# Segment sum of a graph layer: the last 15 edge steps loaded with one 12 KB row per partition, their ids turned on VectorE

### What is the reference?

```python
agg = jax.ops.segment_sum(edge_attr, dst, num_segments=6250)      # edge_attr 200000 x 128, dst sorted
h = jnp.concatenate([x, agg, u[batch]], axis=1)                   # batch is all zero: one row of u
h = jax.nn.relu(h @ W1 + b1)
x = _layernorm(x + h @ W2 + b2, axis=-1)
```

### What was edited?

From step 50 (`TALL`) to step 64 each partition loads its 24 edges of a step as one row of 12 KB. The 24 edges of a row then follow each other in `dst` order, and 64 partitions x 24 edges = 1,536 edges share one span of 32 nodes, with one base id. The ids of these steps are no longer turned by TensorE before step 0: in lap 3 VectorE makes four 32-row transposes and two copies into `edge_node`. Before step 0 there are two more small operations on the base ids and one more comparison, and the small matmuls for the rows of the spans become eight instead of four. The work of levels 1 and 2 in each step is the same.

```diff
+TALL = 10 * LAP
+TURN = 3
+    edge_tall = edge_attr[rest:edges, :].rearrange("(s p r) f -> s p (r f)", p=P, r=RUNS)
-    dst_first = dst[rest:rest + STEP].rearrange("(b p r) -> p b r", b=GROUPS, r=WIDE)
+    dst_first = dst[rest:rest + STEP].rearrange("(p r) -> p r", r=RUNS)
+        def tall_ids_home(part):
+            return edge_node[part, held - 1:TALL - 1:-1, :, :].rearrange("p s c r -> p (c r) s")
...
             def load(t):
-                if t >= DENSE:
+                if t >= TALL:
+                    sp.dma_start(slots[:, t % SLOTS, :, :].rearrange("p c x -> p (c x)"), edge_tall[steps - 1 - t]).then_inc(edges_in[t % SLOTS], 16)
+                elif t >= DENSE:
                     sp.dma_start(slots[:, t % SLOTS, :, :].rearrange("p (b c) x -> p b (c x)", b=GROUPS), edge_wide[steps - 1 - t]).then_inc(edges_in[t % SLOTS], 16)
...
-                A.activation(ids_home(k, held - 1, DENSE - 1), by_steps(wide_ids_ps[k]), ACT.Copy).then_inc(wide_ids_copied, 1)
+                A.activation(ids_home(k, TALL - 1, DENSE - 1), by_steps(wide_ids_ps[k][:, :, tall_parts:]), ACT.Copy).then_inc(wide_ids_copied, 1)
...
+            V.tensor_scalar(tall[:, :], part[:, :], float(tall_parts), None, ALU.is_lt)
...
-            then(V.tensor_tensor(fall[:, :], two[:, :, 0], two[:, :, 1], ALU.subtract))
-            then(V.scalar_tensor_tensor(two[:, :, 1], fall[:, :], dense[:, 0:1], two[:, :, 1], ALU.mult, ALU.add))
+            then(V.tensor_tensor(fall[:, :], low[:, 0:1].broadcast_to([P, SHARE * HALVES]), low[:, :], ALU.subtract))
+            then(V.scalar_tensor_tensor(low[:, :], fall[:, :], tall[:, 0:1], low[:, :], ALU.mult, ALU.add))
+            then(V.tensor_tensor(halved[:, :], two[:, :, 0], two[:, :, 1], ALU.subtract))
+            then(V.scalar_tensor_tensor(two[:, :, 1], halved[:, :], dense[:, 0:1], two[:, :, 1], ALU.mult, ALU.add))
...
+            def turn_tall_ids():
+                of = dst_local[0:SPAN, :, :].rearrange("s w e -> s (w e)").rearrange("s (p r) -> s r p", r=RUNS)
+                for k in range(TILES):
+                    b = k % GROUPS
+                    done = V.transpose(tall_ids[k * SPAN:(k + 1) * SPAN, :, :], of[:, :, b * SPAN:(b + 1) * SPAN])
+                then(done)
+                for g in range(GROUPS):
+                    part = slice(g * HALF, (g + 1) * HALF)
+                    done = V.tensor_copy(tall_ids_home(part), tall_ids[part, :, g:tall_parts:GROUPS])
+                then(done)
...
                         if j == 2:
                             residual(lap - 1, lap - 1)
+                            with dve.If(lap == TURN):
+                                turn_tall_ids()
...
-                    done = T.matmul(row_ps[g * held:(g + 1) * held, h, :], row_src[:, h, :, :].rearrange("p c j -> p (c j)"), ident[:, g::GROUPS],
-                                    start=True, stop=True, tile_position=(0, g * held))
+                    part = slice(g * HALF, (g + 1) * HALF)
+                    T.matmul(row_ps[part, h, 0:tall_steps], row_src[:, 0, :, :].rearrange("p c j -> p (c j)"), ident[:, h:tall_parts:GROUPS],
+                             start=True, stop=True, tile_position=(0, g * HALF))
+                    done = T.matmul(row_ps[part, h, tall_steps:held], row_src[:, h, :, :].rearrange("p c j -> p (c j)"), ident[:, tall_parts + g::GROUPS],
+                                    start=True, stop=True, tile_position=(0, g * HALF))
```

More of the change, by code:

```diff
@@ L81, in residual_gnn_layer @@
     assert HALF <= GROUPS * (held - DENSE) <= P
+    tall_steps = held - TALL
+    tall_parts = GROUPS * tall_steps
+    assert tall_parts <= SPAN and HALF == GROUPS * SPAN
     dst_pairs = dst[rest + STEP:edges].rearrange("(p c h e) -> c p h e", p=P, c=SHARE, h=HALVES)
-    dst_first = dst[rest:rest + STEP].rearrange("(b p r) -> p b r", b=GROUPS, r=WIDE)
+    dst_first = dst[rest:rest + STEP].rearrange("(p r) -> p r", r=RUNS)
     dst_first_tiles = dst[rest:rest + STEP].rearrange("(c p r) -> p c r", c=TILES, r=RUN)
@@ L115, in residual_gnn_layer @@
         dst_local = sb("dst_local", [P, SHARE * HALVES, WIN])
-        first_int = sb("first_int", [P, GROUPS, WIDE], I32)
+        first_int = sb("first_int", [P, RUNS], I32)
         part_int = sb("part_int", [P, 1], I32)
@@ L146, in residual_gnn_layer @@
         dense = sb("dense", [P, 1])
+        tall = sb("tall", [P, 1])
         early = sb("early", [P, 1])
-        fall = sb("fall", [P, SHARE])
+        fall = sb("fall", [P, SHARE * HALVES])
+        halved = sb("halved", [P, SHARE])
+        tall_ids = sb("tall_ids", [P, RUNS, SPAN])
         end = sb("end", [P, 1])
@@ L344, in _ @@
                 sp.wait_ge(out_stored, 16 * pieces)
-                sp.dma_start(first_int[:, :, :].rearrange("p b (c r) -> p (b c) r", c=SHARE), dst_first_tiles).then_inc(first_in, 16)
+                sp.dma_start(first_int[:, :].rearrange("p (c r) -> p c r", c=TILES), dst_first_tiles).then_inc(first_in, 16)
                 with sp.Fori(0, chunks) as c:
@@ L477, in _ @@
             load_x(0)
-            act.dma_start(first_int[:, :, :], dst_first).then_inc(first_in, 16)
+            act.dma_start(first_int[:, :], dst_first).then_inc(first_in, 16)
             act.wait_ge(u_turned, 1)
@@ L750, in _ @@
             dve.wait_ge(first_in, 16)
-            V.tensor_copy(edge_node[:, held, :, :].rearrange("p (b c) r -> p b (c r)", b=GROUPS), first_int[:, :, :])
+            V.tensor_copy(edge_node[:, held, :, :].rearrange("p c r -> p (c r)"), first_int[:, :])
             with dve.Fori(DENSE_LAP, laps) as lap:
@@ L761, in general @@
                 dve.wait_ge(first_in, 32)
-                V.tensor_copy(edge_node[:, 0, :, :].rearrange("p c r -> p (c r)"), first_int[:, :, :].rearrange("p b r -> p (b r)"))
+                V.tensor_copy(edge_node[:, 0, :, :].rearrange("p c r -> p (c r)"), first_int[:, :])
                 dve.wait_ge(ids_copied, SHARE + CHUNKS)
```

### Where does the old version spend its time?

How to read it: one execution, slowest core, us unless ns; L and a number is a source line. 1 busy time by engine, 2 the same in 40 slices (tenths; PEclk the granted TensorE clock), 3 DMA queues, 4 the chain that set the end, 5 groups by cost and what they waited for, 6 DMA issues and landing times.

```text
span 276.3 us, 15282 instructions
## 1 busy us (share of the span) xinstructions
PE 214.3 (78%) x6759; PEld 169.8 (61%) x6759; DVE 167.3 (61%) x426; ACT 51.2 (19%) x100; POOL 41.5 (15%) x49
## 2 busy tenths in 40 slices
PE   0998698786786796696877789895698897867872
PEld 0886577655665665575555668674577675655751
DVE  7833483774674665655773426959928768464542
ACT  0511122211211220220210211322022212121210
POOL 6400020210310300400400200300303002030020
PEclk9999999999999999999996679999899999999997
DMA  7999999999999999999999999999999999999995
GB/s 249 385 388 401 400 399 401 403 399 402 401 400 403 401 400 402 402 400 413 418 409 412 418 414 417 418 411 421 412 419 418 411 423 412 410 420 412 417 402 188
DMA packets 30911, 110.06 MB, mean 398 GB/s; under 512 B 2136, under 2 KB 3502, under 8 KB 30894
## 3 DMA queue, kind: packets, MB, share of 16 engines
q1 hardware_dynamic: 27508, 105.83, 96.1%
q10 hardware_dynamic: 3386, 4.00, 4.1%
HBM read 106.63 MB, written 3.20 MB: 397 GB/s over the span
## 4 chain that ended last, share of the span: by engine, by line
PE 62%; issue 15%; DMA 12%; DVE 6%; POOL 1%; ACT 1%; DVEq 0%; POOLq 0%; ACTq 0%
PE rows_ps L823 33%; PE cols_ps L835 15%; DMA slots<-in_edge_attr 12%; PE hid_ps L867 4%; PE hid_ps L849 3%; PE hid_ps L858 3%; PE hid_ps L843 2%; ACT rows L426 1%; DVE first_of_pair L551 1%; POOL rstd L390 1%; DVE dst_local L561 1%; DVE high L661 1%; DVE lowest L662 1%; DVE stats L641 1%; PE hid_ps L951 1%
## 5 line engine op out<-in xcount | busy, mean ns | idle before, releaser
L823 PE MATMUL rows_ps<-slots,hot 64*32 64x128 f32 x6240 | 113.2, 286 | 36.6 <-issue 32.9
L823 PEld LDWEIGHTS rows_ps<-slots,hot 64*32 64x32 f32 x6240 | 94.0, 110 | 54.2 <-issue 52.2
L619 DVE TENSOR_TENSOR agg_t<-agg_t,cols_ps 128x128 f32 (+1 forms) x65 | 21.6, 332 | 95.6 <-PE cols_ps L835 95.6
L835 PE MATMUL cols_ps<-row_hot,rows 128*128 128x128 f32 (+1 forms) x260 | 55.6, 338 | 12.2 <-ACT rows L426 6.9
L593 DVE TENSOR_TENSOR hot<-edge_node,iota 128x768 f32<-128x768 f32 x65 | 61.9, 952 | 2.7 <-issue 1.6
L426 ACT ACTIVATE rows<-rows_ps 128x256 f32<-128x256 f32 x65 | 25.0, 384 | 178.5 <-PE rows_ps L823 174.6
L835 PEld LDWEIGHTS cols_ps<-row_hot,rows 128*128 128x128 f32 x260 | 40.3, 196 | 25.9 <-issue 14.2
L390 POOL TENSOR_TENSOR rstd<-var_eps,minus_half 128x4 f32<-128x4 f32 (+1 forms) x13 | 16.6, 1276 | 202.7 <-DVE var_eps L650 202.7
L609 DVE TENSOR_TENSOR row_hot<-row_node,iota 128x256 f32<-128x256 f32 (+1 forms) x65 | 38.5, 592 | 0.0
L381 POOL TENSOR_TENSOR z<-x_rows,b_all 128x512 f32<-128x512 f32 (+1 forms) x13 | 17.2, 1321 | 26.5 <-PE hid_ps L843 26.4
L656 DVE TENSOR_SCALAR z<-z,moments,rstd (+1 forms) x49 | 16.7, 398 | 1.0 <-POOL rstd L390 1.0
(11 more groups left out here) (112 smaller groups left out, 64.6 us busy)
## 6 DMA issues: line engine op xcount, KB each, us to landing
slots<-in_edge_attr SPq DMA_DIRECT2D x65, 1536.0 KB, 17.3
x_rows<-in_x ACTq DMA_DIRECT2D x11, 256.0 KB
out<-z SPq DMA_DIRECT2D x11, 256.0 KB
dst_int<-in_dst SPq DMA_DIRECT2D x1, 384.0 KB, 3.9
dst_int<-in_dst ACTq DMA_DIRECT2D x1, 384.0 KB, 4.5
x_rows<-in_x ACTq DMA_DIRECT2D x1, 192.0 KB
out<-z SPq DMA_DIRECT2D x1, 192.0 KB
rest_slot<-in_edge_attr ACTq DMA_DIRECT2D x1, 128.0 KB, 8.8
```

The lines of the kernel that those rows point to most:

```text
L619: V.tensor_tensor(cols, cols, cols_ps[:, 0:n], ALU.add).then_inc(added, 1)
L823: done = T.matmul(rows_ps[i][c * SPAN:(c + 1) * SPAN, h, 0:feats], hot[j][part, c * RUN + r, :], slots[part, j, c, r * feats:(r + 1) * fea ...
L835: done = T.matmul(cols_ps[:, 0:n], rows[i][:, h, :], row_hot[j][:, h, 0:n], start=(h == 0), stop=(h == HALVES - 1))
```

### How fast was the old version?

| | |
|---|---|
| median of 3 runs | 278.43 us (277.78 to 278.43) |
| the profiled execution's own time | 278.17 us |
| its span in the trace | 276.3 us |
| busy share: TensorE matmul, VectorE, ScalarE, GpSimd | 78%, 61%, 19%, 15% |
| queue of edges and stores (q1) | 105.83 MB, 96.1% of 16 DMA engines' span |
| all DMA | 110.06 MB, mean 398 GB/s over the span |

### What happened to the run time?

The edit saved 0.81% of the run time.

The changed kernel takes **275.98 us** (median of 6 runs, 275.71 to 276.14) against 278.43 us: 2.45 us less between the medians; the ratio is 0.9919, 95% interval 0.9909 to 0.9930, or 2.0 to 2.5 us. Its profiled span is 274.4 us against 276.3 us.

What follows compares the result with a forecast made beforehand. The prediction took the edge stream on the 16 DMA engines to bound the kernel: 278.43 us less 1.05 us for fewer rows, added work hidden, gave about 277.4 us. It forecast 277.5 us, 8 times in 10 between 276.5 and 278.6.

Steps and rivals of the forecast that it cites:

- the DMA stream bounds the kernel: Every long window: the edge stream keeps all 16 DMA engines busy, 401 GB/s with 3 KB rows, 415 to 417 with 6 KB.
- a row less saves 0.55 ns, so 15 steps 1.05 us: Edge loads of the last 15 steps: 128 rows fewer each save 0.07 us a step, about 1.05 us in all.
- nothing else in the change reaches the stream, so that the sum is 278.43 - 1.05: Whole kernel: the added work should not reach the stream, leaving about 277.4 us.
- turning the ids on VectorE costs 5.5 us, hidden: Lap 3, once: four transposes at 0.95 us and two copies under 1 us each, within VectorE's 7.5 us idle a lap.
- The loads in flight: Lap 3: loads already under way cover some 15 us of a late TensorE.
- the start is about half a microsecond later, without effect: Before step 0: extra operations delay level 1 by half a microsecond while four further loads are still under way.
- The rival, rows of 12 KB no faster or holding up the shorter rows of x, at 279.3 us: Long-row loads: no gain, and lap 3's stall and the slower start show, 279.3 us; slower was given 0.10.

### Why the prediction fell short: the rows paid as forecast, the moved buffers were not in the sum

The change made the kernel 2.45 us faster (275.98 us against 278.43), where 277.5 us, between 276.5 and 278.6, had been forecast. The main cause is two gains of nearly equal size in a stream of DMA rows that bounds the kernel everywhere: the last 15 steps' rows of 12 KB, 1.25 us, and a shift of `x_rows` (the buffer into which x is loaded) and the buffers around it to a multiple of 256 bytes in each partition, 1.1 us, which came from the size of the change's scratch columns.

- **That the DMA stream bounds the kernel: right.** The DMA share stayed at 1.01 to 1.03 in every long window, and a lead of 0.90 MB at 260 us, worth 2.2 us at 416 GB/s, is nearly the whole gain.
- **That a row less saves 0.55 ns, so 15 steps 1.05 us: right.** With the long rows alone put into the kernel before it took 277.18 us, 1.25 us less (ratio 0.9955, 0.9941 to 0.9969, or 0.9 to 1.6 us); 35 such steps gave 2.58 us.
- **That nothing else in the change reaches the stream, so that the sum is 278.43 - 1.05: this step failed.** The place of the buffers stood in the sum at nothing, and it was worth 1.1 us. With the rows put back to 6 KB and all else of the change kept, 277.26 us were left, 1.17 us under the kernel before. The trace of the kernel before could not show the cause, but the whole diff and the addresses could: new buffers ahead of `x_rows`, `z` (the buffer of results) and the weights. Two columns of 4 and 8 bytes take 32 bytes each and shift the rest by 64 bytes modulo 256, from 192 bytes behind a multiple of 256 onto one. The kernel before with one unused 64-byte buffer, and no other edit, took 277.29 us (ratio 0.9964, 0.9950 to 0.9977); the changed kernel pushed back to the old place modulo 256 took 277.12 us. `x_rows` alone moved gave 0.8 us (277.55 us): in the 4 us in which x is loaded the stream then runs at 405 to 406 GB/s instead of 398 to 400. Which of the other buffers bring the rest is open.
- **That turning the ids on VectorE costs 5.5 us, hidden: too small, and hidden all the same.** The four transposes took 2.07 us each, where 0.95 had been taken from an operation of another kind, and the whole 9.3 us, more than the 7.5 us that VectorE idles in a lap; TensorE waited 7.7 us once for its one-hot matrix. The loads in flight, sized in the prediction at some 15 us, covered it: 401 GB/s from 84 to 100 us.
- **That the start is about half a microsecond later, without effect: too small, without effect.** The first sums of edges on TensorE began at 13.3 us instead of 12.4, and the stream was ahead by 0.14 MB at 20 us all the same.
- **The rival, rows of 12 KB no faster or holding up the shorter rows of x, at 279.3 us: not here, but real.** The 0.9 us that it adds to 278.43 had no row behind them. With 15 and 35 steps it did not show. With all 65 steps as 12 KB rows the stage ran at 425 GB/s instead of 401, yet at the start the 128 KB of edges that fill no step landed 22.5 us after their issue instead of 8.8, TensorE waited 14 us for them and for the weights and biases, the DMA ran at 139 GB/s for 12 us, and the kernel took 276.04 us.

Why a longer row is cheaper follows in good part from the same thing. The slots, the five buffers into which the edges are loaded, also start 128 bytes behind a multiple of 256. Moved onto one, with no change of any row, the kernel before took 271.03 us (ratio 0.9735, 0.9721 to 0.9750). Its rate with 3 KB and 6 KB rows became 417 and 422 GB/s; with the slots at their old place it is 401 and 416. The step from 3 KB to 6 KB, from which the prediction took the price of a row, is then 5 GB/s instead of 15: about two thirds of that price was the place where the row starts, and a third is left on it. The Trainium skill, "DMA: Bandwidth & Descriptors", section "How a descriptor splits into AXI transactions", says of what a transaction reads that it must start on a 256-byte boundary, and that bytes fetched ahead of an unaligned start still cost beats of 32 bytes. If a row written into SBUF, the on-chip memory, is counted in the same way, which is this text's assumption, a 3 KB row at 128 bytes takes 100 beats instead of 96, and 401 GB/s would become 418, an estimate from that section. The trace agrees, with 417. For 6 KB rows (196 beats for 192) the same estimate is 425, where 422 was measured.

With moved slots the changed kernel took 271.54 us and so brought nothing more in the median, though its 12 KB rows moved 428 GB/s against 422. In its profiled execution the stream fell to 356 GB/s from 156 to 168 us, as TensorE freed slots late, which costs 1.7 us; one of its four executions took 269.86 us. And ahead of that stretch, at 120 us, it had no lead in bytes over the kernel before with moved slots, where the two kernels with the slots at their old place were 0.26 MB apart (one trace of each). So the 1.1 us of `x_rows` and its neighbours was seen in bytes only beside slots off a multiple of 256. Why TensorE was late, and why that gain does not add to the one of the slots, is open.

### What carries over to other kernels?

Where DMA rows bound a kernel, look at the address of every DMA buffer modulo 256 before tuning the length of its rows: 128 unused bytes ahead of the slots were worth 7.3 us here, three times the change under study. A diff that adds or resizes an on-chip buffer can move every buffer behind it, as it did here, so a gain or loss in a stage that the edit does not touch is to be checked with an unused buffer of that size in the old kernel. And gains of places need not add: the one of `x_rows` did not show once the slots were moved. Rows made longer can delay the short rows of another queue, as they did here at the start, where the first products wait for them.

### What did the runs show of the hardware that was not expected?

- A DMA row into SBUF that starts off a multiple of 256 bytes costs extra: edge rows of 3 KB moved 401 GB/s from 128 bytes behind it, 417 GB/s on it; for rows of 6 KB 416 and 422; for 12 KB 426 and 428, x rows on it in both. Offsets of 128 bytes (edges) and 192 bytes (x) were tried, and no others.
- A transpose on VectorE of 32 partitions x 768 elements, read here 24 elements apart, took 2.07 us, more than twice the 0.95 us of a comparison of 128 x 768.
- With 12 KB rows instead of 3 KB rows in the queue of the edges from the start, one load of 128 KB on another queue landed in 22.5 us instead of 8.8.
